# A causal mask, a bias and a table multiply moved between engines in an attention kernel on one Trainium2 core

## The chip, the core and the metric

The kernel runs on one core of a Trainium2 chip. The core has five engines that run their own instruction queues side by side and meet only at semaphores: TensorE (PE in the profile; its weight loads are PEld), VectorE (DVE), ScalarE (ACT), GpSimd (POOL) and SyncE (SP, which issues the transfers here). The metric is device time in microseconds, lower is better.

## What is computed

The inputs are 4 sequences of 1,024 tokens with 128 features. The program normalises them, modulates them, runs a causal attention of 16 heads of 64 with a relative position term, adds the result through a gate, normalises again, and runs a two-layer local attention with feed-forward parts. The change lies in the causal attention. Cut to what matters:

```python
q, k, v = jnp.einsum('bsx,xAnh->Abnsh', input, w)
q = q + q_bias[:, None, :]
a = jnp.einsum('bnqh,bnkh->bnqk', q, k) * h ** (-0.5)
emb = jnp.einsum('sf,fnh->nsh', sins, positional * FREQS ** (-0.5))
pos_scores = jnp.einsum('bnqh,nvh->bnqv', q, emb) * h ** (-0.5)
a = a + relative_causal(pos_scores)
mask = jnp.tril(jnp.ones((s, s), dtype=bool))
a = jax.nn.softmax(jnp.where(mask, a, NEG_INF), axis=-1)
o = jnp.einsum('bnqk,bnkh->bqnh', a, v).reshape(b, s, n * h)
```

The position term is folded into the product of q and k: q is widened to 128 rows (64 of the head, 64 made of sines and cosines), k likewise, and one multiplication with a table `qa` of 128 x 1024 gives the rows of q their scales and angles.

## The kernel before

`add_attention` (from line 374) works through 64 heads, written out one after the other: 4 groups of heads, in each the 4 sequences, in each a slot of 4 heads (`SLOT`). `n` is the number of a head, `e` is 0 for even heads and 1 for odd ones.

Numbers are kept as a high part and a low part, so that products come near full precision. For q: TensorE projects half a sequence into the bank `g0` (`project`, L501, `u` = 0 and 1), VectorE adds the bias and multiplies by the table in one instruction (`take_q`, L745 to 749) into `qf`, GpSimd makes the high part and the low part (`split_q`, L843 to 848). For k and v: ScalarE takes the high part and VectorE the low part (`take`, `take_k`, `take_v`), at the steps 2 and 3.

A head has four steps, `u` = 0 to 3. In each, two blocks of 128 queries are worked on, one long in the banks `scA` and one short in `scB` (`PAIRED`: tiles 6 and 0, 7 and 1, 4 and 2, 5 and 3; a tile t has t + 1 blocks of 128 keys). For each:

1. TensorE: `scores` (L518): three matmuls for each chunk of 512 keys, and then one more, L526, that adds the mask of the diagonal block: the mask `nat` is loaded as weights and multiplied by an identity.
2. VectorE: `maximum` (L772): the negated maximum of the row, a reduction of the whole block in PSUM.
3. ScalarE: `exp` (L680): the exponential into `p32`, with the row's sum as a second result in `den`.
4. TensorE: `turn` (L529): transposes blocks of `p32` into the banks `turned`.
5. ScalarE: `high_parts` (L693), out of `turned` into `ph`; VectorE: `low_parts` (L783), the rest into `pl`. Each step has two or three such loads (`l`).
6. TensorE: `outputs` (L542): the product with v into the bank `po`; at step 0 for the tiles 2 to 5 of the head before, at step 2 for the tiles 0, 1, 6 and 7 of its own. It waits on `pl_ready`, which counts the low parts.
7. ScalarE: `take_out` copies `po` to `oh` and `ol`; GpSimd adds them (`combine`, L850). VectorE makes the reciprocals of the sums (`reciprocal`, L791, at step 3); SP stores them to memory and loads them back broadcast over rows (`reciprocals`, L458: L461 and L464); GpSimd multiplies by them (`normalise`, L856). At step 3 of an even head and at step 1 of an odd one TensorE multiplies by the output weights (`product`, L554) and VectorE adds that to `X` (`add_product`, L766).

Everything is ordered by hand. The scores of step u + 1 are made during step u. TensorE's order in an even step: projection, scores A, scores B, `outputs`, two loads of transposes. In an odd one: scores A, projection, scores B, first transposes, product if there is one, the other transposes. VectorE's order in an even step: maximum A, maximum B, projection's part, low parts; in an odd one:

```python
next_maximum(n, u, 0)
projected(u)
next_maximum(n, u, 1)
if has_product(h, u):
    add_product(...)
if u == NP4 - 1:
    reciprocal(n, e)
for l in loads(u):
    low_parts(n, u, l)
```

ScalarE's order in an even step: projection's part, exp A, exp B, high parts, `take_out`; in an odd one: projection's part, exp A, first high parts, exp B, the other high parts. GpSimd does, for each head: both halves of `split_q` for the next head, `combine`, `normalise`.

Of the kernel before, what the change touches and what calls it, by code (L numbers as in the profile page):

```python
# [6 lines left out]
F32R = mybir.dt.float32r  # L7
BF16 = mybir.dt.bfloat16
ALU = mybir.AluOpType
ACT = mybir.ActivationFunctionType  # L10
# [3 lines left out]
P = 128  # L14
# [4 lines left out]
CH = 512  # L19
# [27 lines left out]
def add_mod_and_weights(nc, m, i, scratch):  # L47

    with ExitStack() as ctx:
# [74 lines left out]
        def _(dve):  # L124
# [21 lines left out]
            dve.tensor_copy(m.identb[:, :], m.ident[:, :])  # L146
            dve.tensor_copy(m.sel[:, :, :], sel32[:, :, :])
            dve.tensor_copy(m.nat[:, :], masks[:, 0:P])
            dve.tensor_copy(m.identr[:, :], m.ident[:, :])
            for k in range(2):  # L150
                part = masks[:, P + P * k:2 * P + P * k].unsqueeze(1).broadcast_to([P, LH // 2, P])
                dve.tensor_copy(m.lmask[:, k, :].rearrange("p (q w) -> p q w", w=P), part)
# [221 lines left out]
def add_attention(nc, m, i, scratch, dinv):  # L374
# [5 lines left out]
    with ExitStack() as ctx:  # L380
# [22 lines left out]
        wv_in = sem("wv_in")  # L403
        wo_in = [sem("woA_in"), sem("woB_in")]
        g0_ready, o_ready, added = sem("g0_ready"), sem("o_ready"), sem("added")
        qf_ready, qh_ready, ql_ready = sem("qf_ready"), sem("qh_ready"), sem("ql_ready")
        kh_ready, kl_ready = sem("kh_ready"), sem("kl_ready")
        vh_ready, vl_ready = sem("vh_ready"), sem("vl_ready")
        sc_ready = [sem("scA_ready"), sem("scB_ready")]
        mx_ready = [sem("mxA_ready"), sem("mxB_ready")]  # L410
        exp_done = [sem("expA_done"), sem("expB_done")]
        pt_ready, ph_ready, pl_ready = sem("pt_ready"), sem("ph_ready"), sem("pl_ready")
# [18 lines left out]
        def loads(u):  # L431
            return [l for w, l in LOADS if w == u]
# [59 lines left out]

        @block.tensor
        def _(pe):
            def three(out, w_hi, w_lo, x_hi, x_lo, stop=True):

                pe.matmul(out, w_hi, x_hi, start=True, stop=False)  # L497
                pe.matmul(out, w_hi, x_lo, start=False, stop=False)  # L498
                return pe.matmul(out, w_lo, x_hi, start=False, stop=stop)  # L499

            def project(bank, what, c, e, p, b):  # L501

# [15 lines left out]
            def scores(u, s, qs, ks):  # L518

                t = PAIRED[u][s]  # L520
                rows = slice(P * t, P * t + P)
                for k0 in range(0, P * (t + 1), CH):
                    k = slice(k0, min(k0 + CH, P * (t + 1)))
                    mm = three(sc[s][:, k], qh[qs][:, rows], ql[qs][:, rows], kh[ks][:, k], kl[ks][:, k],
                               k.stop < rows.stop)
                mm = pe.matmul(sc[s][:, rows], m.identr[:, :], m.nat[:, :], start=False, stop=True)  # L526
                mm.then_inc(sc_ready[s], 1)

            def turn(n, u, l):  # L529
# [136 lines left out]
        def _(act):  # L666
            def take(src, count, what, c, p, r):
# [7 lines left out]
                elif what == "v":  # L675
                    act.activation(v[r][:, 2 * c:2 * c + 2, :, 0, :],
                                   src[:, :].rearrange("p (t h d) -> p t h d", t=2, h=SLOT), ACT.Copy, scale=QKV_C)\
                       .then_inc(vh_ready, 1)

            def exp(n, u, s, e):  # L680
                t = PAIRED[u][s]
                w = P * (t + 1)
                act.wait_ge(mx_ready[s], NP4 * n + u + 1)
                act.activation(p32[s][u % 2][:, 0:w], sc[s][:, 0:w], ACT.Exp, bias=nm[:, s, u % 2:u % 2 + 1],  # L684
                               accum_out=den[:, e, t:t + 1]).then_inc(exp_done[s], 1)

            def next_exp(n, u, s, e):
                if u < NP4 - 1:
                    exp(n, u + 1, s, e)
                else:  # L690
                    exp(n + 1, 0, s, 1 - e)
# [14 lines left out]
                ins.then_inc(out_taken, 1)  # L706

            for k, (what, c) in enumerate(FIRST):
                if what != "q":
                    take(first_bank[k % 4], k, what, c, 0, 0)  # L710
            for s in range(2):
                exp(0, 0, s, 0)
            for group in range(PAIRS // 2):
                for r in range(B):
                    it = B * group + r
                    for h in range(SLOT):
                        n, e = SLOT * it + h, h % 2

                        def projected(u):
                            what, c = projection(h, u)  # L720
                            if what != "q":
                                take(g0, len(FIRST) + NP4 * n + u, what, c, 1 - h // 2, 1 - r % 2)

                        for u in range(NP4):
                            projected(u)
                            next_exp(n, u, 0, e)
                            if u % 2 == 0:
                                next_exp(n, u, 1, e)
                                for l in loads(u):
                                    high_parts(n, u, l)  # L730
                                if u == 0:
                                    take_out(2 * n + 1, slice(1, 3), 1 - e)
                                else:
                                    act.wait_ge(ot_ready, n + 2)
                                    take_out(2 * n + 2, slice(0, 4, 3), e)
                            else:
                                high_parts(n, u, 0)
                                next_exp(n, u, 1, e)
                                for l in loads(u)[1:]:
                                    high_parts(n, u, l)  # L740
            take_out(2 * HEADS + 1, slice(1, 3), 1)

        @block.vector
        def _(dve):
            def take_q(src, count, c, head):  # L745
                x = slice(CH * c, CH * c + CH)
                dve.wait_ge(g0_ready, count + 1)
                dve.scalar_tensor_tensor(out=qf[:, 1 - c, :], in0=src[:, :], scalar=m.bias[:, bass.ds(head, 1)],  # L748
                                         in1=qa[:, x], op0=ALU.add, op1=ALU.mult).then_inc(qf_ready, 1)

            def take_k(src, c, p, pairs):
                x = slice(CH * c, CH * c + CH)
                for h in range(2):
# [18 lines left out]
            def maximum(n, u, s):  # L772
                w = P * (PAIRED[u][s] + 1)
                dve.wait_ge(sc_ready[s], NP4 * n + u + 1)
                dve.tensor_reduce(nm[:, s, u % 2:u % 2 + 1], sc[s][:, 0:w], AX.X, ALU.max, negate=True).then_inc(mx_ready[s], 1)  # L775

            def next_maximum(n, u, s):
# [18 lines left out]
                dve.reciprocal(rcp[:, e, :], den[:, e, :]).then_inc(rcp_ready, 1)  # L796

            for k, (what, c) in enumerate(FIRST):
                if what == "q":
                    take_q(first_bank[k % 4], k, c, 0)  # L800
                elif what == "k":
                    take_k(first_bank[k % 4], c, 0, 0)
                else:
                    take_v(first_bank[k % 4], c, 0, 0)
            for s in range(2):
                maximum(0, 0, s)
            for group in range(PAIRS // 2):
                for r in range(B):
                    it = B * group + r
                    now, later = group, group if r < B - 1 else (group + 1) % (PAIRS // 2)  # L810
                    for h in range(SLOT):
                        n, g, e = SLOT * it + h, 2 * it + h // 2, h % 2

                        def projected(u):
                            what, c = projection(h, u)
                            if what == "q":
                                dve.wait_ge(ql_ready, 2 * n + 2 - c)
                                take_q(g0, len(FIRST) + NP4 * n + u, c, SLOT * now + h + 1 if h < 3 else SLOT * later)
                            elif what == "k":
                                take_k(g0, c, 1 - h // 2, g + 1)  # L820
                            else:
                                take_v(g0, c, 1 - r % 2, it + 1)

                        for u in range(NP4):
                            next_maximum(n, u, 0)
                            if u % 2 == 0:
                                next_maximum(n, u, 1)
                                projected(u)
                            else:
                                projected(u)  # L830
                                next_maximum(n, u, 1)
                                if has_product(h, u):
                                    add_product(po, 2 * g + e, e, (r - 1) % B if h < 2 else r)
                                if u == NP4 - 1:
                                    reciprocal(n, e)
                            for l in loads(u):
                                low_parts(n, u, l)
            add_product(po, HEADS, 0, B - 1)
            add_product(g0, HEADS + 1, 1, B - 1)

        @block.gpsimd
        def _(pool):
            def split_q(count, c, qs):  # L843
                x = slice(CH * c, CH * c + CH)
                pool.wait_ge(qf_ready, count + 1)
                pool.tensor_tensor(qh[qs][:, x], qf[:, 1 - c, :], a.zero[:, :].broadcast_to([P, CH]), ALU.add).then_inc(qh_ready, 1)  # L846
                pool.wait_ge(qh_ready, count + 1)
                pool.tensor_tensor(ql[qs][:, x], qf[:, 1 - c, :], qh[qs][:, x].bitcast(F32), ALU.subtract).then_inc(ql_ready, 1)  # L848
# [665 lines left out]
def build(nc, i, scratch, dinv, out):  # L1514
    with ExitStack() as ctx:
# [2 lines left out]
        m.X = sb("X", [P, B * S])  # L1518
        m.ident = sb("ident", [P, P])
        m.identb = sb("identb", [P, P], BF16)  # L1520
        m.nat = sb("nat", [P, P], F32R)
        m.identr = sb("identr", [P, P], F32R)
        m.mean = sb("mean", [P, P])
        m.oneh = sb("oneh", [P, 8, 8])
        m.sel = sb("sel", [8, 8, P], F32R)
# [77 lines left out]
```

## Time and profile before

| | |
|---|---|
| median of 3 runs | 2279.81 us (2278.75 to 2279.95) |
| profiled execution, its own time | 2277.82 us |
| its span, from the first instruction to the last | 2276.0 us |
| TensorE, matmuls | 2093.1 us busy, 92% of the span |
| VectorE | 1758.9 us, 77% |
| ScalarE | 1633.2 us, 72% |
| GpSimd | 1003.0 us, 44% |
| the causal attention | from about 84 to 1383 us of the span |

A busy time is the time in which an engine had at least one instruction at work. Instructions of one engine overlap a little, so durations can't be added up without care: the distance from one start to the next tells more. In a timeline a row is: start, duration, engine, line, operation, result <- inputs, shapes, count, and in brackets the idle time of that engine ahead of it and what ended it.

### The profile page before, as it was taken

To read this page: it belongs to the slowest core of one execution; us is meant where nothing else is said; L and a number is where in the kernel's file an instruction comes from. 1 tells how busy PE (TensorE), PEld (TensorE's weight loads), DVE (VectorE), ACT (ScalarE), POOL (GpSimd) and SP (SyncE) were. 2 spreads that over 40 slices of the span, in tenths; PEclk is the share of its full clock that TensorE was granted. 3 is DMA by queue.
4 is the path that set the end of the run, shared out by engine and by line. 5 is a ranking of instruction groups with operands and counts; after the bars stand their busy time and mean duration, and the time that the engine had idled before them with its cause. 6 is when DMAs were issued, how large, how long until landed. Compare 5 with 4: busy or idle time off the path is not lost. (4 is left out here: it accounts for less than half of the span.)

```text
span 2276.0 us, 42708 instructions
## 1 busy us (share of the span) xinstructions
PE 2093.1 (92%) x15799; PEld 1750.9 (77%) x15863; DVE 1758.9 (77%) x2965; ACT 1633.2 (72%) x4051; POOL 1003.0 (44%) x690
## 2 busy tenths in 40 slices
PE   5699999999999999999999995799998789999877
PEld 2599999999989999999999981577775457777634
DVE  3777777777787778777777874899995569999656
ACT  2477777777777777777777772599996349999832
POOL 3444444444444444444444444355552115555410
PEclk9799999999999999999999996799999899999989
DMA  5010001100011110011000012011110001111000
GB/s 180 20 18 15 11 15 27 23 16 15 15 20 24 17 15 15 15 27 23 15 12 15 20 29 102 19 32 32 30 29 13 0 14 30 30 29 34 18 1 37
DMA packets 96220, 59.91 MB, mean 26 GB/s; under 512 B 71202, under 2 KB 79820, under 8 KB 95444
## 3 DMA queue, kind: packets, MB, share of 16 engines
q1 hardware_dynamic: 96020, 57.25, 10.7%
q8 instruction: 125, 2.05, 0.5%
q14 instruction: 75, 0.61, 0.2%
HBM read 34.16 MB, written 6.55 MB: 18 GB/s over the span
## 5 line engine op out<-in xcount | busy, mean ns | idle before, releaser
L788 DVE TENSOR_TENSOR plA<-turned,phA 128x512 fp32r<-128x512 f32 (+3 forms) x512 | 285.2, 583 | 243.5 <-ACT phA L698 243.2
L846 POOL TENSOR_TENSOR qh<-qf,zero 128x512 fp32r<-128x512 f32 x130 | 135.1, 1039 | 619.5 <-DVE qf L748 619.5
L684 ACT ACTIVATE p32A<-scA,nm 128x896 f32<-128x896 f32 (+3 forms) x257 | 245.6, 956 | 223.5 <-DVE nm L775 222.7
L698 ACT ACTIVATE phA<-turned 128x512 fp32r<-128x512 f32 (+3 forms) x512 | 251.0, 516 | 70.3 <-PE turned L538 70.3
L775 DVE TENSOR_REDUCE nm<-scA 128x1 f32<-128x896 f32 (+3 forms) x257 | 261.2, 1016 | 9.2 <-PE scA L526 9.2
L538 PE MATMUL turned<-ident,p32A 128*128 128x128 f32 x1664 | 243.9, 275 | 0.0
L1151 ACT ACTIVATE pb_l<-s_ps_l,nm_l,r_l 128x128 f32<-128x128 f32 x512 | 228.6, 468 | 13.2 <-DVE nm_l L1294 11.0
L550 PE MATMUL po<-phA,vhl 128*128 128x256 f32 (+1 forms) x902 | 220.5, 282 | 0.0
L1339 POOL TENSOR_TENSOR pb_l<-pb_l,rs_l 128x512 f32<-128x512 f32 x128 | 160.3, 1252 | 128.8 <-DVE rs_l L1300 128.8
L551 PE MATMUL po<-plA,vhl 128*128 128x256 f32 (+1 forms) x902 | 213.5, 282 | 0.0
L538 PEld LDWEIGHTS turned<-ident,p32A 128*128 128x128 f32 x1664 | 181.4, 141 | 16.9 <-issue 16.9
L497 PE MATMUL scA<-kh,qh 128*128 128x512 f32 (+3 forms) x514 | 191.9, 373 | 1.1 <-ACT p32A L684 1.1
L1351 POOL TENSOR_TENSOR t_l<-qk_l,tab_of 128x512 f32<-128x512 f32 x64 | 83.2, 1300 | 238.3 <-DVE t_l L1275 152.2
L498 PE MATMUL scA<-kl,qh 128*128 128x512 f32 (+3 forms) x514 | 184.0, 358 | 0.0
L499 PE MATMUL scA<-kh,ql 128*128 128x512 f32 (+3 forms) x514 | 183.6, 357 | 0.0
L860 POOL TENSOR_TENSOR ot<-oh,rb 64x1024 f32<-64x1024 f32 x65 | 154.9, 2383 | 43.7 <-DMA rb<-denominators 42.1
L848 POOL TENSOR_TENSOR ql<-qf,qh 128x512 fp32r<-128x512 f32 x130 | 168.4, 1296 | 10.2
L551 PEld LDWEIGHTS po<-plA,vhl 128*128 128x128 f32 x902 | 172.9, 192 | 0.0
L550 PEld LDWEIGHTS po<-phA,vhl 128*128 128x128 f32 x902 | 172.2, 191 | 0.0
L1069 PE MATMUL s_ps_l<-kT_l,qT_l 64*64 64x128 f32 x2048 | 143.1, 280 | 24.0 <-issue 19.0
L854 POOL TENSOR_TENSOR oh<-oh,ol 64x1024 f32<-64x1024 f32 x65 | 155.3, 2390 | 15.3 <-ACT ol L705 10.3
L1069 PEld LDWEIGHTS s_ps_l<-kT_l,qT_l 64*64 64x64 f32 x2048 | 111.5, 135 | 35.6 <-issue 35.6
(215 smaller groups left out, 6272.4 us busy)
## 6 DMA issues: line engine op xcount, KB each, us to landing
rb<-denominators SPq DMA_DIRECT2D x64, 256.0 KB, 4.3
vs_l<-v_l SPq DMA_DIRECT2D x126, 128.0 KB, 2.3
split_weights<-whl SPq DMA_DIRECT2D x2, 2048.0 KB, 7.0
wts<-split_weights SPq DMA_DIRECT2D x10, 384.0 KB, 4.1
X<-in_xT_dram SPq DMA_DIRECT2D x1, 2048.0 KB
tab_of<-in_rot_dram SPq DMA_DIRECT2D x2, 1024.0 KB
out_dram<-X SPq DMA_DIRECT2D x4, 512.0 KB
w<-in_qkv_dram SPq DMA_DIRECT2D x1, 1536.0 KB, 7.5
```

The costliest lines, as they stand in the source:

```text
L497: pe.matmul(out, w_hi, x_hi, start=True, stop=False)
L498: pe.matmul(out, w_hi, x_lo, start=False, stop=False)
L499: return pe.matmul(out, w_lo, x_hi, start=False, stop=stop)
L538: mm = pe.transpose(turned[l][:, P * (at + j - j0):P * (at + j - j0) + P], src[:, P * j:P * j + P], m.ident[:, :])
L550: pe.matmul(po[:, to], w, ph[b][:, j, cols], start=(j == 0), stop=False)
L551: mm = pe.matmul(po[:, to], w, pl[b][:, j, cols], start=False, stop=(j == t + 1))
L684: act.activation(p32[s][u % 2][:, 0:w], sc[s][:, 0:w], ACT.Exp, bias=nm[:, s, u % 2:u % 2 + 1], accum_out=den[:, e, t:t + 1]).then_inc(exp ...
L698: act.activation(half_block(ph, t, j0, j1), src, ACT.Copy).then_inc(ph_ready, 1)
L775: dve.tensor_reduce(nm[:, s, u % 2:u % 2 + 1], sc[s][:, 0:w], AX.X, ALU.max, negate=True).then_inc(mx_ready[s], 1)
L788: dve.tensor_tensor(half_block(pl, t, j0, j1), src, half_block(ph, t, j0, j1).bitcast(F32), ALU.subtract).then_inc(pl_ready, 1)
L1069: mm = pe.matmul(s_ps[64 * win:64 * win + 64, e, P * q:P * q + P], qT[rows, q, 64 * win:64 * win + 64], kT[rows, q, P * x + 64 * win:P * x ...
L1151: ins = act.activation(pb[:, e, q, :], s_ps[:, e, P * q:P * q + P], ACT.Exp, bias=nm[:, e, q:q + 1], scale=r[:, t % X, h:h + 1], accum_out ...
```

## The change

Four things change in `add_attention`, with what they need around them:

- The mask matmul L526 is gone. Ahead of each maximum VectorE adds the mask to the diagonal block in PSUM, in place, and waits for its own result (`masked`). `nat` is an fp32 tile now; the copy of the identity, `identr`, is gone.
- `take_q` moves from VectorE to ScalarE and only adds the bias. GpSimd multiplies by the table, in place, ahead of its two other instructions on each half.
- ScalarE's order in odd steps: exp B stands behind the second load of high parts.
- VectorE's order in step 3: the reciprocal stands behind the low parts.

```diff
-            dve.tensor_copy(m.identr[:, :], m.ident[:, :])
...
-            def three(out, w_hi, w_lo, x_hi, x_lo, stop=True):
+            def three(out, w_hi, w_lo, x_hi, x_lo):
...
-                return pe.matmul(out, w_lo, x_hi, start=False, stop=stop)
+                return pe.matmul(out, w_lo, x_hi, start=False, stop=True)
...
-                    mm = three(sc[s][:, k], qh[qs][:, rows], ql[qs][:, rows], kh[ks][:, k], kl[ks][:, k],
-                               k.stop < rows.stop)
-                mm = pe.matmul(sc[s][:, rows], m.identr[:, :], m.nat[:, :], start=False, stop=True)
+                    mm = three(sc[s][:, k], qh[qs][:, rows], ql[qs][:, rows], kh[ks][:, k], kl[ks][:, k])
                 mm.then_inc(sc_ready[s], 1)
...
+            def take_q(src, count, c, head):
+                act.wait_ge(g0_ready, count + 1)
+                act.activation(qf[:, 1 - c, :], src[:, :], ACT.Identity, bias=m.bias[:, head:head + 1]).then_inc(qf_ready, 1)
...
-                            if what != "q":
+                            if what == "q":
+                                act.wait_ge(ql_ready, 2 * n + 2 - c)
+                                take_q(g0, len(FIRST) + NP4 * n + u, c, SLOT * now + h + 1 if h < 3 else SLOT * later)
+                            else:
                                 take(g0, len(FIRST) + NP4 * n + u, what, c, 1 - h // 2, 1 - r % 2)
...
                                 high_parts(n, u, 0)
+                                high_parts(n, u, 1)
                                 next_exp(n, u, 1, e)
-                                for l in loads(u)[1:]:
-                                    high_parts(n, u, l)
+                                high_parts(n, u, 2)
...
-            def take_q(src, count, c, head):
-                x = slice(CH * c, CH * c + CH)
-                dve.wait_ge(g0_ready, count + 1)
-                dve.scalar_tensor_tensor(out=qf[:, 1 - c, :], in0=src[:, :], scalar=m.bias[:, bass.ds(head, 1)],
-                                         in1=qa[:, x], op0=ALU.add, op1=ALU.mult).then_inc(qf_ready, 1)
...
                 dve.wait_ge(sc_ready[s], NP4 * n + u + 1)
+                dve.tensor_tensor(sc[s][:, w - P:w], sc[s][:, w - P:w], m.nat[:, :], ALU.add).then_inc(masked[s], 1)
+                dve.wait_ge(masked[s], NP4 * n + u + 1)
                 dve.tensor_reduce(nm[:, s, u % 2:u % 2 + 1], sc[s][:, 0:w], AX.X, ALU.max, negate=True).then_inc(mx_ready[s], 1)
...
-                                if u == NP4 - 1:
-                                    reciprocal(n, e)
                             for l in loads(u):
                                 low_parts(n, u, l)
+                            if u == NP4 - 1:
+                                reciprocal(n, e)
...
                 pool.wait_ge(qf_ready, count + 1)
+                pool.tensor_tensor(qf[:, 1 - c, :], qf[:, 1 - c, :], qa[:, x], ALU.mult).then_inc(qm_ready, 1)
+                pool.wait_ge(qm_ready, count + 1)
                 pool.tensor_tensor(qh[qs][:, x], qf[:, 1 - c, :], a.zero[:, :].broadcast_to([P, CH]), ALU.add).then_inc(qh_ready, 1)
...
-        m.nat = sb("nat", [P, P], F32R)
-        m.identr = sb("identr", [P, P], F32R)
+        m.nat = sb("nat", [P, P])
```

The first two projections of q, ahead of the first head, move in the same way.

## Rows read from the trace of the kernel before

**Rows 1.** Stretches: length; busy PE, PEld, DVE, ACT, POOL; granted clock; DMA share; GB/s.

```profile
500.00:1000.00 500.00, 500.00 (x3456) 454.16 (x3455) 392.42 (x684) 377.55 (x885) 240.39 (x153) 1.00 0.11 17
```

**Rows 2.** Timeline: last low part (DVE) ahead of `outputs`, and its first matmul (PE).

```profile
593.01 0.33 PE L550 MATMUL po<-phB,vhl 128*128 128x256 f32 x1
...
602.06 0.41 DVE L788 TENSOR_TENSOR plB<-turned,phB 128x256 fp32r<-128x256 f32 x1
603.29 0.33 PE L550 MATMUL po<-phB,vhl 128*128 128x256 f32 x1
...
612.39 0.41 DVE L788 TENSOR_TENSOR plA<-turned,phA 128x256 fp32r<-128x256 f32 x1
612.89 0.35 PE L550 MATMUL po<-phB,vhl 128*128 128x256 f32 x1
...
621.73 0.41 DVE L788 TENSOR_TENSOR plB<-turned,phB 128x256 fp32r<-128x256 f32 x1
622.30 0.33 PE L550 MATMUL po<-phB,vhl 128*128 128x256 f32 x1
...
632.10 0.41 DVE L788 TENSOR_TENSOR plA<-turned,phA 128x256 fp32r<-128x256 f32 x1
632.62 0.34 PE L550 MATMUL po<-phB,vhl 128*128 128x256 f32 x1
```

**Rows 3.** Timeline of PE around a mask matmul.

```profile
602.42 0.22 PE L526 MATMUL scA<-nat,identr 128*128 128x128 f32 x1
602.48 0.45 PE L497 MATMUL scB<-kh,qh 128*128 128x512 f32 x1
602.77 0.39 PE L498 MATMUL scB<-kl,qh 128*128 128x512 f32 x1
```

**Rows 4.** Groups by line, shapes apart: count | busy us, mean ns | idle before.

```profile
L788 DVE TENSOR_TENSOR plB<-turned,phB 128x128 fp32r<-128x128 f32 x64 | 18.1, 282 | 0.0
...
L748 DVE SCALAR_TENSOR_TENSOR qf<-g,bias,qa 128x512 f32<-128x512 f32 x129 | 95.8, 742 | 5.9 <-PE g L499 5.9
...
L684 ACT ACTIVATE p32B<-scB,nm 128x512 f32<-128x512 f32 x64 | 43.5, 679 | 0.0
...
L848 POOL TENSOR_TENSOR ql<-qf,qh 128x512 fp32r<-128x512 f32 x130 | 168.4, 1296 | 10.2
```

**Rows 5.** Timeline of DVE in the first layer norm: an instruction and one that needs it.

```profile
64.83 0.68 DVE L236 TENSOR_TENSOR ln_dev<-ln_dev,ln_rb 128x512 f32<-128x512 f32 x1
65.54 0.55 DVE L239 TENSOR_SCALAR ln_dev<-ln_dev,mod 128x512 f32<-128x512 f32 x1
```

**Rows 6.** Timeline of DVE: low parts that waited, in steps 3 and 1.

```profile
610.94 0.69 DVE L788 TENSOR_TENSOR plA<-turned,phA 128x512 fp32r<-128x512 f32 x1 [0.52 <-ACT phA L698]
611.78 0.69 DVE L788 TENSOR_TENSOR plB<-turned,phB 128x512 fp32r<-128x512 f32 x1
...
621.12 0.69 DVE L788 TENSOR_TENSOR plA<-turned,phA 128x512 fp32r<-128x512 f32 x1 [0.36 <-ACT phA L698]
```

**Rows 7.** Timeline of ACT in step 0 of the even head.

```profile
613.97 1.12 ACT L684 ACTIVATE p32A<-scA,nm 128x1024 f32<-128x1024 f32 x1 [1.95 <-DVE nm L775]
...
615.92 0.98 ACT L698 ACTIVATE phA<-turned 128x512 fp32r<-128x512 f32 x2 [0.29 <-PE turned L538]
```

**Rows 8.** Stretches, columns as in rows 1: the low parts of steps 2 and 3.

```profile
625.96:632.51 6.55, 6.55 (x38) 5.39 (x38) 6.37 (x13) 5.45 (x13) 1.35 (x1) 1.00 0.08 3
```

**Rows 9.** From reciprocal to product: timeline, SP's own waits, the page's DMA issues.

```profile
610.23 0.19 DVE L796 RECIPROCAL rcp<-den 128x8 f32<-128x8 f32 x1
...
624.92 2.39 POOL L860 TENSOR_TENSOR ot<-oh,rb 64x1024 f32<-64x1024 f32 x1 [0.66 <-DMA rb<-denominators]
...
628.45 1.02 PE L556 MATMUL po<-ot,wo 128*128 128x512 f32 x2
...
SPq L464 <- DMA denominators<-rcp: 529.3, 58, 10.6
...
rb<-denominators SPq DMA_DIRECT2D x64, 256.0 KB, 4.3
```

More of the change, by code:

```diff
@@ L405, in add_attention @@
         g0_ready, o_ready, added = sem("g0_ready"), sem("o_ready"), sem("added")
-        qf_ready, qh_ready, ql_ready = sem("qf_ready"), sem("qh_ready"), sem("ql_ready")
+        qf_ready, qm_ready, qh_ready, ql_ready = sem("qf_ready"), sem("qm_ready"), sem("qh_ready"), sem("ql_ready")
         kh_ready, kl_ready = sem("kh_ready"), sem("kl_ready")
@@ L409, in add_attention @@
         sc_ready = [sem("scA_ready"), sem("scB_ready")]
+        masked = [sem("maskedA"), sem("maskedB")]
         mx_ready = [sem("mxA_ready"), sem("mxB_ready")]
@@ L708, in _ @@
             for k, (what, c) in enumerate(FIRST):
-                if what != "q":
+                if what == "q":
+                    take_q(first_bank[k % 4], k, c, 0)
+                else:
                     take(first_bank[k % 4], k, what, c, 0, 0)
@@ L715, in _ @@
                     it = B * group + r
+                    now, later = group, group if r < B - 1 else (group + 1) % (PAIRS // 2)
                     for h in range(SLOT):
@@ L720, in projected @@
                             what, c = projection(h, u)
-                            if what != "q":
+                            if what == "q":
+                                act.wait_ge(ql_ready, 2 * n + 2 - c)
+                                take_q(g0, len(FIRST) + NP4 * n + u, c, SLOT * now + h + 1 if h < 3 else SLOT * later)
+                            else:
                                 take(g0, len(FIRST) + NP4 * n + u, what, c, 1 - h // 2, 1 - r % 2)
@@ L798, in _ @@
             for k, (what, c) in enumerate(FIRST):
-                if what == "q":
-                    take_q(first_bank[k % 4], k, c, 0)
-                elif what == "k":
+                if what == "k":
                     take_k(first_bank[k % 4], c, 0, 0)
-                else:
+                elif what == "v":
                     take_v(first_bank[k % 4], c, 0, 0)
@@ L809, in _ @@
                     it = B * group + r
-                    now, later = group, group if r < B - 1 else (group + 1) % (PAIRS // 2)
                     for h in range(SLOT):
@@ L815, in projected @@
                             what, c = projection(h, u)
[L816 to L819, printed above, removed]
+                            if what == "k":
                                 take_k(g0, c, 1 - h // 2, g + 1)
-                            else:
+                            elif what == "v":
                                 take_v(g0, c, 1 - r % 2, it + 1)
```

## The prediction

> **What bounds the kernel now.** I read first the busy time by stretch. In half a millisecond out of the middle of the attention TensorE is busy all the time, VectorE 78%, ScalarE 76%, GpSimd 48% [rows 1]. That makes TensorE look like the bound, and the change takes work off it. So I asked next whether TensorE alone sets the pace, in the order of time. A head has four steps; at the even ones TensorE does `outputs`, and these need the last low parts (L788) of the step before. I cut two heads at the starts of `outputs` (L550) and set the end of the last low part beside each [rows 2]. From start to start:
> - odd head, step 0 to 2: 593.01 to 603.29, 10.28 us. The last low part ends at 602.47, 0.82 early.
> - odd head's step 2 to even head's step 0: 9.60. It ends at 612.80, 0.09 early.
> - even head, step 0 to 2: 9.41. It ends at 622.14, 0.16 early.
> - even head's step 2 to odd head's step 0: 10.32. It ends at 632.51, 0.11 early.
>
> The sum is 39.61 us for two heads, 32 times in the kernel. The reader is to see that in three of the four stretches a second chain arrives together with TensorE: `outputs`, transposes, ScalarE's high parts, VectorE's low parts, VectorE's maximum, ScalarE's exponential, high parts, low parts, and `outputs` again. About 0.09 us from the last low part to the matmul is all that it needs, as [rows 2] show at 612.89. TensorE never waits, but the chain has no room. A term that leaves TensorE is therefore worth something only where the chain gets shorter too.
>
> **The mask on TensorE.** From a mask matmul to the next one it is 0.06 us, and that next one takes 0.45 where the one behind it, of the same size, takes 0.39: 0.12 us for each mask [rows 3]. There are (4 x 64 + 1) x 2 = 514, so 62 us at most, and 0.48 in each of the four stretches.
>
> **The mask on VectorE.** 128x128 from PSUM took 282 ns (L788's smallest form) [rows 4]. VectorE starts an instruction 0.08 us before the one in front has ended (611.78 + 0.69 against 612.39) [rows 2, 6], but where it waits for its own result it starts 0.03 after it (64.83 + 0.68 against 65.54) [rows 5]. Add and wait lengthen the queue by 0.28 - 0.08 + 0.11 = 0.31 us. No row shows VectorE writing PSUM: below, 0.20 (the wait costs nothing); above, 0.45, which is three fifths of the 742 ns of L748 [rows 4], an operation on four times the columns. I take 0.31, as L788 reads PSUM at the same width. The Trainium skill (VectorE: DVE Perf Modes, The DRAIN you can't avoid) says that a semaphore after each VectorE instruction adds nothing. By that the sum below would come to 2283. The trace disagrees by 0.11 us [rows 5].
>
> **Stretch by stretch.**
> *Odd head, step 0 to 2.* The low parts were 0.82 early, one q multiply leaves VectorE before them (0.74 [rows 4], 0.66 without the overlap) and two adds come (0.62). TensorE stays the bound: 10.28 - 0.48 = 9.80.
>
> *Odd step 2 to even step 0.* The add in front of scA's maximum delays the exponential and all high and low parts by 0.31; the add for scB falls in an idle time of 0.52 [rows 6]. exp B now stands behind the second high part, which VectorE waited for between 610.94 + 0.69 and 611.78: 0.15, with the overlap 0.23 [rows 6]. The reciprocal is out of the way but stood in the idle time. 9.60 + 0.31 - 0.23 = 9.68. TensorE needs 9.12 now; it waits for the rest.
>
> *Even head, step 0 to 2.* Of the add at its beginning about 0.04 gets through, since ScalarE idled 0.29 before the high parts [rows 7]. The one before the second maximum counts in full. The new order takes away the wait of 0.36 at 621.12 [rows 6], of which I take 0.33 (the third high part comes next). ScalarE's q bias costs as much as an exponential of this size with its bias column, 679 ns [rows 4]; in step 0 it falls in the 1.95 that ScalarE idles before the exponential [rows 7], in step 1, behind the two copies of `take_out`, it ends by my count just as the maximum does. Behind it is queued the exponential, which needs that maximum anyhow; its other wait, for GpSimd's low half of the head before, is long over. 0.07 of the 0.16 was slack. 9.41 + 0.04 + 0.31 - 0.33 - 0.07 = 9.36.
>
> *Even step 2 to odd step 0.* VectorE is busy for 6.37 of the 6.55 us from the low parts of step 2 to the end of those of step 3 [rows 8]: maximum, k's low parts, maximum, the product's sum, reciprocal. Two adds come (0.62), the reciprocal leaves (0.11), and the idle 0.18 with two lost overlaps (0.16) is swallowed: 10.32 + 0.17 = 10.49.
>
> **The moved reciprocal.** It is issued behind the last low part, so at the odd head's end it finishes not at 610.42 but 0.02 after the next `outputs`: 2.5 us later against them [rows 2, 9]. Behind it hang SP's two transfers: the denominators' landing is waited for 529.3 / 58 = 9.1 us, and the broadcast lands 4.3 us after its issue [rows 9]; with 0.4 for issues 13.8. Then comes GpSimd's normalise (2.39), which already waits for that transfer (0.66 at 624.92), and then TensorE's product at 628.45, which had 1.14 to spare [rows 9]. Now the product can't start before 0.02 + 13.8 + 0.06 + 2.39 = 16.3 after the even head's first `outputs`. From product to the odd head's `outputs` it was 4.17, less two masks 3.93: the two even stretches take 20.2, against 9.36 + 10.49 = 19.85 by VectorE. The transfers scatter (the longest wait is 10.6 [rows 9]), so I take 20.23 for the mean of the later of the two.
>
> **q's table on GpSimd.** One more multiply for each half, at L848's 1296 ns [rows 4]. Two of them put the sum of the output halves (`combine`) about 1.1 us later in a head, since the first half's bias comes earlier than before; the transfer above ends later still, so this is hidden. Were the cover gone, 1.1 would sit on 1.14 of slack.
>
> **Sum.** 9.80 + 9.68 + 20.23 = 39.71, against 39.61: 0.1 us x 32 = 3 us. The copy of the identity for the mask goes at the start, under other work. There two multiplies stand before the first scores: 2.6 at most, 2 after the earlier start of ScalarE. At the end nothing but that transfer is left for the last normalise to wait for, so the later reciprocal adds its 2.5. Together about 8 us: the profiled execution's 2277.8 would be 2286, and with its median 2 us above it, 2288.
>
> **Rivals.**
> 1. *The mask leaves TensorE and nothing else catches up* (faster). For it: TensorE busy 500 of 500 [rows 1]. Against it: three stretches end within 0.16 of VectorE's low parts [rows 2]. It decides where the low parts come 0.5 earlier than I place them. In full 62 less, plus the 4.5 at both ends: 2222; in part up to 2265. 0.17.
> 2. *The broadcast still arrives in time* (no change, or little faster). If the transfers take 13.1, half as far below their mean as the longest wait lies above it, the even stretches are VectorE's 19.85, and two heads take 39.33: 9 us less, 4.5 more, 2275; with some heads late up to 2284. 0.15.
> 3. *The add into PSUM costs 0.45.* It counts in the second stretch, twice in the third and twice in the fourth, 0.14 each. Then VectorE's 20.4 passes the transfer, and two heads take 40.0 to 40.3: 2298 to 2307. Its place is the VectorE queue of even heads; from 0.40 on it decides. 0.18.
>
> The forecast, 2280 to 2298, has 0.50.
>
> **How the numbers follow.** A measurement of this kernel can tell about 0.2%, 4.6 us, from no change: same is 2275 to 2284. Of the forecast I put 0.10 there and 0.40 above. Rival 1 is all faster; rival 2 is half faster (0.08) and half same (0.07); rival 3 is slower. Faster 0.25, same 0.17, slower 0.58. The range leaves out most of rival 1 and what a still dearer add would give: 2258 to 2310.
>
> **What would show it.** Right: TensorE's busy share in the attention falls to about 95%, its new idle time ends on VectorE's low parts (`outputs`) and on GpSimd's normalise (the product of even heads, about 1 us); the mask add near 0.28 us; a head pair of 39.7. Wrong: the product of even heads not waiting; `outputs` starting straight after a matmul in all stretches with a pair near 37.8 (rival 1); the add's row at 0.4 or its wait longer than 0.03 (rival 3).

## The result and the profile after

The changed kernel takes **2302.51 us** in the median of four runs (2300.12 to 2303.44), the kernel before 2279.28 beside it: a ratio of 1.0103, with a 95% interval of 1.0086 to 1.0121. It is 23 us slower. The profiled execution has a span of 2301.7 us, 25.6 more than that of before.

The half millisecond out of the middle of the attention, with the columns of [rows 1]:

```profile
500.00:1000.00 500.00, 482.89 (x3206) 426.69 (x3204) 409.44 (x820) 402.95 (x920) 299.05 (x200) 1.00 0.10 17
```

TensorE is busy 97% of it instead of all the time, and VectorE, ScalarE and GpSimd have more to do in a pair of heads: work was taken off the engine that looked like the bound, and the pair got longer. The waits of the attention (150 to 1340 us; total, times, longest) name the place, and SP's own say what stands behind it:

```profile
POOL ot L860 <- DMA rb<-denominators: 95.2, 60, 2.6
...
PE po L554 <- POOL ot L860: 18.7, 19, 1.8
...
PE po L554 <- issue: 13.0, 11, 2.0
```

```profile
SPq L464 <- DMA denominators<-rcp: 567.0, 60, 11.2
```

TensorE waits for the normalised outputs of the head before, ahead of the product (L554 now, L556 before), in all thirty even heads: 31.7 / 30 = 1.06 us each. GpSimd's normalise waits 95.2 / 60 = 1.6 us for SP's broadcast in every head. One pair of heads in order of time; the starts of `outputs` (L548 now) answer to [rows 2], the rest to [rows 9]:

```profile
662.01 0.41 DVE L792 TENSOR_TENSOR plA<-turned,phA 128x256 fp32r<-128x256 f32 x1
662.34 0.19 DVE L800 RECIPROCAL rcp<-den 128x8 f32<-128x8 f32 x1
662.48 0.39 PE L548 MATMUL po<-phB,vhl 128*128 128x256 f32 x1
662.56 0.36 SPq L461 DMA_DIRECT2D denominators<-rcp  x1
671.11 0.45 SPq L464 DMA_DIRECT2D rb<-denominators  x1
671.94 0.31 PE L548 MATMUL po<-phB,vhl 128*128 128x256 f32 x1
672.58 2.39 POOL L854 TENSOR_TENSOR oh<-oh,ol 64x1024 f32<-64x1024 f32 x1
676.28 2.37 POOL L860 TENSOR_TENSOR ot<-oh,rb 64x1024 f32<-64x1024 f32 x1 [1.31 <-DMA rb<-denominators]
678.70 1.12 PE L554 MATMUL po<-ot,wo 128*128 128x512 f32 x2 [0.70 <-POOL ot L860]
679.66 0.60 PE L536 MATMUL turned<-ident,p32B 128*128 128x128 f32 x4
682.77 0.28 PE L548 MATMUL po<-phB,vhl 128*128 128x256 f32 x1
692.65 0.28 PE L548 MATMUL po<-phB,vhl 128*128 128x256 f32 x1
702.26 0.39 PE L548 MATMUL po<-phB,vhl 128*128 128x256 f32 x1
```

The reader is to see one unbroken chain: reciprocal ready at 662.53, just after the even head's first `outputs`; the first transfer goes out at once, the second only 8.6 us later; normalise 5.2 after that; the product 0.05 after the end of normalise; `outputs` of the odd head 4.07 after the product. GpSimd's sum of the halves (L854) was over at 674.97, so its longer queue is not what is waited for. The pair shown is one of the shorter ones. From the first `outputs` (97.94 before, 99.21 now) to the last (1365.45 and 1384.51) there are 32 pairs in each trace: 39.61 us each before and 40.17 now, 17.8 us in all. The start gives 1.3 more, the last product 2.8 more, and 3.8 lies in the layers behind the attention, which the change doesn't touch: that part took between 894.8 and 901.2 us in the profiled executions of this study. So the profiled executions lie 25.6 us apart and the medians 23.2.

The mask add (two groups of the lines by shape: count | busy us, mean ns) and its neighbour in the timeline:

```profile
L777 DVE TENSOR_TENSOR scB<-scB,nat 128x128 f32<-128x128 f32 x257 | 74.8, 291 | 1.0
...
L777 DVE TENSOR_TENSOR scA<-scA,nat 128x128 f32<-128x128 f32 x257 | 74.6, 290 | 14.8 <-PE scA L499 11.4
```

```profile
692.15 0.30 DVE L777 TENSOR_TENSOR scA<-scA,nat 128x128 f32<-128x128 f32 x1
692.49 0.96 DVE L779 TENSOR_REDUCE nm<-scA 128x1 f32<-128x768 f32 x1
```

### The profile page after: what moved, and what is told of

Read it like the earlier page. It is cut to its first block and busy times, and to the rows that moved or that the text cites. A ratio compares the mean times of both kernels' runs of the same rounds, so it can differ in the third digit from the quotient of the medians.

```text
span 2301.7 us, 42387 instructions
## 1 busy us (share of the span) xinstructions
PE 2089.4 (91%) x15349; PEld 1698.9 (74%) x15349; DVE 1821.9 (79%) x3348; ACT 1715.5 (75%) x4181; POOL 1169.1 (51%) x820
## 5 line engine op out<-in xcount | busy, mean ns | idle before, releaser
L844 POOL TENSOR_TENSOR qf<-qf,qa 128x512 f32<-128x512 f32 x130 | 167.1, 1285 | 405.7 <-ACT qf L680 405.7
L700 ACT ACTIVATE phA<-turned 128x512 fp32r<-128x512 f32 (+3 forms) x512 | 245.5, 517 | 19.6 <-PE turned L536 19.6
L548 PE MATMUL po<-phA,vhl 128*128 128x256 f32 (+1 forms) x902 | 220.7, 282 | 0.0
L536 PEld LDWEIGHTS turned<-ident,p32A 128*128 128x128 f32 x1664 | 186.8, 141 | 19.1 <-issue 16.9
L548 PEld LDWEIGHTS po<-phA,vhl 128*128 128x128 f32 x902 | 172.6, 191 | 0.0
L854 POOL TENSOR_TENSOR oh<-oh,ol 64x1024 f32<-64x1024 f32 x65 | 155.4, 2391 | 13.5 <-ACT ol L707 8.5
```

Source lines behind the costliest of these rows:

```text
L536: mm = pe.transpose(turned[l][:, P * (at + j - j0):P * (at + j - j0) + P], src[:, P * j:P * j + P], m.ident[:, :])
L548: pe.matmul(po[:, to], w, ph[b][:, j, cols], start=(j == 0), stop=False)
L700: act.activation(half_block(ph, t, j0, j1), src, ACT.Copy).then_inc(ph_ready, 1)
```

## The experiments

**Theory 1** is the prediction's: the later reciprocal, with SP's two transfers behind it, holds the product of even heads. **Theory 2**: the adds in VectorE's queue are what is paid for. All results in one table; the four stretches are means over the some thirty pairs between 150 and 1340 us, in the order of [rows 2], and "pair" is first to last `outputs` divided by 32.

| kernel | us (median) | ratio to before, 95% | odd 0-2 | odd 2-even 0 | even 0-2 | even 2-odd 0 | pair |
|---|---|---|---|---|---|---|---|
| before | 2277.5 to 2279.3 | 1 | 10.28 | 9.60 | 9.42 | 10.32 | 39.61 |
| changed | 2302.51 | 1.0103 (1.0086-1.0121) | 9.88 | 9.62 | 9.46 | 11.22 | 40.17 |
| e1 reciprocal back | 2283.03 | 1.0023 (1.0013-1.0033) | 9.98 | 9.61 | 9.43 | 10.60 | 39.62 |
| e2 late reciprocal alone | 2303.96 | 1.0117 (1.0100-1.0134) | 10.28 | 9.61 | 9.42 | 11.08 | 40.36 |
| e3 mask alone | 2301.92 | 1.0108 (1.0091-1.0125) | 9.97 | 9.87 | 9.87 | 10.67 | 40.37 |
| e4 q alone | 2283.56 | 1.0030 (1.0019-1.0042) | 10.29 | 9.61 | 9.54 | 10.35 | 39.80 |
| e5 no mask | 2278.63 | 1.0007 (0.9998-1.0017) | 9.88 | 9.30 | 9.30 | 11.13 | 39.57 |
| e6 no mask, reciprocal back | 2245.93 | 0.9866 (0.9849-0.9882) | 9.98 | 9.30 | 9.30 | 10.01 | 38.58 |
| e7 reciprocal back, old order | 2301.65 | 1.0110 (1.0093-1.0126) | 9.97 | 9.86 | 9.69 | 10.67 | 40.19 |
| e8 mixed | 2266.58 | 0.9952 (0.9935-0.9969) | 10.08 | 9.54 | 9.41 | 10.15 | 39.18 |
| e9 mixed, more | 2260.83 | 0.9920 (0.9907-0.9934) | 10.08 | 9.38 | 9.35 | 10.15 | 38.96 |
| e10 mixed, most | 2254.80 | 0.9895 (0.9880-0.9910) | 9.98 | 9.38 | 9.35 | 10.16 | 38.86 |
| e11 mixed by a rule | 2250.28 | 0.9884 (0.9868-0.9901) | 9.97 | 9.38 | 9.25 | 10.13 | 38.73 |

**e1: the reciprocal back in its old place**, all else as changed.

```diff
+                                if u == NP4 - 1:
+                                    reciprocal(n, e)
                             for l in loads(u):
                                 low_parts(n, u, l)
-                            if u == NP4 - 1:
-                                reciprocal(n, e)
```

> The changed kernel with the reciprocal of the denominators back in front of the last low parts; masks and q stay as changed. Theory 1 (the later reciprocal sets the end of the even heads through its two transfers): the product of even heads no longer waits, the two even stretches fall from 20.7 us to 19.9-20.1, a pair of heads from 40.17 to about 39.5, and the last normalise comes 2.8 earlier: 2276 to 2286. Theory 2 (the price is the two adds in VectorE's queue): the reciprocal's 0.11 us stand in that queue again, the even stretches stay at 20.6 or more: 2300 to 2306.

2283.03, inside theory 1's interval. Against the kernel before, measured beside each, the changed kernel is 23.2 us slower and this one 5.5: some 18 us come back from moving one instruction of 0.19 us. In its timeline normalise no longer waits for the transfer, and the product starts without a wait:

```profile
626.00 2.40 POOL L860 TENSOR_TENSOR ot<-oh,rb 64x1024 f32<-64x1024 f32 x1
...
628.79 1.02 PE L554 MATMUL po<-ot,wo 128*128 128x512 f32 x2
```

Normalise ended 0.39 before that product. Theory 2 falls as the explanation of the whole. The two even stretches take 9.43 + 10.60 = 20.03, as theory 1 had them; the pair is 39.62, not the 39.5 that I expected: the last even stretch, 10.60, now ends 0.05 us after VectorE's low parts. So theory 2's price is there, as the next bound beneath the first.

**e2: the late reciprocal alone**, in the kernel before.

```diff
-                                if u == NP4 - 1:
-                                    reciprocal(n, e)
                             for l in loads(u):
                                 low_parts(n, u, l)
+                            if u == NP4 - 1:
+                                reciprocal(n, e)
```

> The kernel before with nothing changed but the reciprocal's place, behind the last low parts. Theory 1: the even stretches become 0.05 + 14.07 + 2.38 + 0.07 + 4.2 = 20.8 us instead of 19.73, so 1.05 x 32 + 2.8 more: about 2315 (2308 to 2321), with TensorE waiting about 1 us for the product of even heads. Theory 2: one instruction of 0.19 us moved on an engine that idles a fifth of the time: within 5 us of the kernel before.

2303.96: 26.5 us slower, as much as the whole change. Its waits show the broadcast late and TensorE waiting for the product 20 times in the 29 heads:

```profile
POOL ot L860 <- DMA rb<-denominators: 133.3, 59, 3.2
...
PE po L556 <- POOL ot L860: 9.9, 11, 1.2
...
PE po L556 <- issue: 6.3, 9, 1.3
```

The mechanism is as expected, the size 11 us short of it. The path from reciprocal to normalise was 13.80 us in the mean here, against 14.07 in the changed kernel, from which the expectation was worked out: 0.27 x 32 = 8.6 us. Why the same two transfers take 13.80, 13.83 (e5) and 14.07 us in three kernels stays open.

**e3: the mask alone on VectorE**, in the kernel before.

```diff
-                mm = pe.matmul(sc[s][:, rows], m.identr[:, :], m.nat[:, :], start=False, stop=True)
...
+                dve.tensor_tensor(sc[s][:, w - P:w], sc[s][:, w - P:w], m.nat[:, :], ALU.add).then_inc(masked[s], 1)
+                dve.wait_ge(masked[s], NP4 * n + u + 1)
```

> The kernel before with nothing changed but the mask: added by VectorE in PSUM, q's table still VectorE's, the reciprocal and ScalarE's order as before. Theory 1 (each add costs VectorE's chain 0.32 us where the chain is as late as TensorE): odd head 9.88 + 9.92, even head 9.75 + 10.7, a pair 40.25: 2300 (2290 to 2312), with outputs waiting for low parts in three of the four stretches and no wait for the product. Theory 2 (VectorE idles enough to take the adds for nothing): TensorE's gain lands, 2225 to 2270.

2301.92, within 2 us of the middle of the expectation. The waits (TensorE's weight loads first):

```profile
PEld po L548 <- DVE plB L788: 26.9, 58, 0.8
PEld po L548 <- DVE plA L788: 23.2, 59, 0.4
...
PE po L548 <- DVE plA L788: 11.2, 59, 0.2
...
PE po L548 <- DVE plB L788: 9.2, 29, 0.3
```

Now `outputs` waits for VectorE's low parts and the product for nobody. The add is the same 290 ns. So the mask's move by itself, without the late reciprocal, costs as much as the whole change too.

**e4: q alone** on ScalarE and GpSimd; masks, reciprocal and ScalarE's order as before.

```diff
-                dve.scalar_tensor_tensor(out=qf[:, 1 - c, :], in0=src[:, :], scalar=m.bias[:, bass.ds(head, 1)],
-                                         in1=qa[:, x], op0=ALU.add, op1=ALU.mult).then_inc(qf_ready, 1)
...
+                act.activation(qf[:, 1 - c, :], src[:, :], ACT.Identity, bias=m.bias[:, head:head + 1]).then_inc(qf_ready, 1)
...
+                pool.tensor_tensor(qf[:, 1 - c, :], qf[:, 1 - c, :], qa[:, x], ALU.mult).then_inc(qm_ready, 1)
+                pool.wait_ge(qm_ready, count + 1)
```

> The kernel before with nothing changed but q: bias on ScalarE, table on GpSimd; masks on TensorE, reciprocal and ScalarE's order as before. Theory 1: TensorE still has every one of its terms and sets the pace, a pair stays at 39.6, 1.3 us more ahead of the first scores: 2276 to 2284. Rival: GpSimd's 2.6 us more in a head make its sum of the halves late, and the product of even heads waits up to 0.3 us: up to 2290.

2283.56, 6.1 us slower. The time lies at the upper end of theory 1's interval, but its reason fails: the pair did not stay at 39.6, it took 39.80. The rival's place is wrong too: normalise ended 0.8 us before the product. Even 0-2 grew by 0.13 and ends 0.05 after VectorE's low parts; with 0.04 in the stretch behind it that is 0.17 x 32 = 5.4, and 1.0 came at the start. What lengthens the chain there was not tried alone: ScalarE's q bias (0.70 us) now stands in front of an exponential on the way to these low parts.

**e5 and e6: no mask at all**, with the reciprocal late and back. The causal mask inside the diagonal blocks is left out, so these tell of time alone.

```diff
-                dve.tensor_tensor(sc[s][:, w - P:w], sc[s][:, w - P:w], m.nat[:, :], ALU.add).then_inc(masked[s], 1)
-                dve.wait_ge(masked[s], NP4 * n + u + 1)
```

> The changed kernel, reciprocal late as changed, without the adds of the mask: the causal mask inside the diagonal blocks is left out on every engine. Theory 1 (the even heads hang on the reciprocal's transfers): the two even stretches stay at 20.6 to 20.7 us, only the odd head gains (9.85 + 9.2), a pair about 39.7: 2286 to 2292. Theory 2 (the adds on VectorE hold the changed kernel): a pair falls to 38.0 to 38.8: 2230 to 2258.

> The same without the adds, and the reciprocal back in front of the last low parts: the mask inside the diagonal blocks is left out. Theory 1: both holds are gone, TensorE alone sets the pace, 9.85 + 9.15 + 9.0 + 9.85 = 37.9 for a pair, up to 38.4 where GpSimd's later sum holds the product: 2222 to 2245. Theory 2 is the same here; a rival that neither adds nor transfers hold it but ScalarE does leaves a pair above 39.0: over 2258.

With the reciprocal late, taking every mask away leaves the even stretches at 9.30 + 11.13 = 20.43 us, against 20.68 with all the adds, and TensorE still waits for the product (e5's waits):

```profile
PE po L554 <- POOL ot L858: 17.2, 19, 2.0
...
PE po L554 <- issue: 11.0, 10, 2.0
```

With the reciprocal back, the same even stretches are 19.31 and the kernel 2245.93. So the reciprocal's place is worth 32.7 us where no mask stands in its way, and some 18 where the adds do (e1). e5 came out 7 us below its interval, again with the shorter transfers (13.83), and e6 0.9 us above its own. e6's window:

```profile
500.00:1000.00 500.00, 499.62 (x3345) 444.95 (x3344) 367.07 (x649) 417.56 (x961) 311.26 (x208) 1.00 0.11 19
```

TensorE is busy all the time; and still three stretches end 0.05 to 0.13 us after VectorE's low parts, and a pair takes 38.58 where I had counted 37.9 for TensorE alone. A busy share of 100% doesn't say that nothing else arrives at the same time.

**e7: reciprocal back and ScalarE's old order.**

```diff
                                 high_parts(n, u, 0)
-                                high_parts(n, u, 1)
                                 next_exp(n, u, 1, e)
-                                high_parts(n, u, 2)
+                                for l in loads(u)[1:]:
+                                    high_parts(n, u, l)
```

> The changed kernel with the reciprocal back and ScalarE's exponential of the second score tile again in front of the second high part in odd steps. Theory (the new order is worth 0.23 us in odd step 2 to even step 0 and 0.33 in even step 0 to 2): a pair 39.62 + 0.5 = 40.1 to 40.2, 2297 to 2303. Rival (ScalarE has room, the order is worth nothing): 2279 to 2285.

2301.65, in the expected interval: the new order is worth 18.6 us. Odd 2-even 0 loses 0.24 (I had 0.23), even 0-2 0.26 (0.33).

**e8 to e11: the mask where VectorE has room.** All four: as changed, reciprocal back, and a function says which tiles (head parity e, step u, score tile s) VectorE masks; the others are TensorE's again. Each run has one of the four lines below the `def`.

```diff
+        def on_dve(e, u, s):
+            return e == 1 and (u in (1, 2) or (u, s) == (3, 1))          # e8
+            return e == 1 and (u in (1, 2) or (u, s) == (3, 1)) or (e, u) == (0, 1)    # e9
+            return e == 1 and u > 0 or e == 0 and u == 1                 # e10
+            return u in (1, 3) or (e, u) == (1, 2)                       # e11
```

> The changed kernel with the reciprocal back, and VectorE adding the mask only for the odd head's step 2, its step 1 and the second tile of its step 3, where its queue had room; every other mask is TensorE's again. Theory: odd head 9.92 + 9.60, even head 9.43 + 10.15 to 10.25, a pair 39.1 to 39.2: 2263 to 2270. Rival (the stretches pass on what they gain, or the split costs what it brings): a pair of 39.5 or more, 2277 or more.

> As the mixed kernel e8, and VectorE adds the mask for the even head's step 1 too: TensorE is relieved of two masks in the stretch from odd step 2 to even step 0, where the low parts came 0.33 us early, and VectorE's two adds stand at the beginning of even step 0, where ScalarE waited before its high parts. Theory: 10.08 + 9.30 to 9.35 + 9.41 to 9.46 + 10.15, a pair 38.95 to 39.05: 2258 to 2264. Rival (the adds at the even head's beginning reach its low parts in full, 0.64 against 0.26 early): a pair of 39.3, 2268 to 2272.

> As e9, and VectorE adds the mask for both tiles of the odd head's step 3. Theory: odd step 0 to 2 gains 0.10 on TensorE, odd step 2 to even step 0 has 0.33 less 0.24 early and loses 0.23 to the add in front of the first maximum: a pair 39.05 to 39.15, 2261 to 2268, no better than e9. Rival (that add falls into idle time as the second one does): 38.85 to 38.95, 2255 to 2261.

> As e10, and VectorE adds the mask for both tiles of the even head's step 3 too, so that it now masks every tile of steps 1 and 3 and the odd head's step 2. Theory (an add at the beginning of an even step is free, because there ScalarE waits 0.7 us for transposes and VectorE 1.1 us for high parts): even step 0 to 2 loses 0.2 on TensorE and becomes 9.15, the rest stays, a pair 38.65: 2246 to 2251. Rival (the stretch behind it, which ends 0.06 us after VectorE's low parts, is held by VectorE from end to end and grows by 0.3 to 0.6): a pair 38.95 to 39.3, 2257 to 2270.

e8, e9 and e11 came out in their intervals; e10 was better than its theory and fell to its rival, 2254.80, 0.2 below that one's interval: the add in front of the first maximum of odd step 3 cost nothing. Where it stands, at the beginning of an even step, ScalarE is about to wait for transposes and VectorE for high parts. e11 was made on that reading, from these rows of e10's even step 2:

```profile
617.52 0.77 ACT L707 ACTIVATE phA<-turned 128x512 fp32r<-128x512 f32 x2 [0.71 <-PE turned L543]
...
618.15 0.89 DVE L804 TENSOR_TENSOR plA<-turned,phA 128x512 fp32r<-128x512 f32 x2 [1.13 <-ACT phA L707]
```

The stretch behind it did not grow (10.16 to 10.13), but even 0-2 fell by 0.10 only, not 0.20: it now ends 0.13 after the low parts. **e11 takes 2250.28 us, 1.2% less than the kernel before and by the two ratios 2.2% less than the changed one.**

## Why the prediction came out as it did

**Direction and cause: right.** Slower had 0.58, the time lies in the wide range (though not in the forecast's own 2280 to 2298), and the chain that it named (late reciprocal, two transfers, normalise, product of even heads) is shown by e1 and e2, each undoing or doing that one step. Rivals 1 and 2 are out: TensorE's gain did not land, and the broadcast was late in every even head.

**The number was 14 us low, and one term of the sum was mis-sized: "the two even stretches take 20.2"** (20.23 with the scatter). They took 20.68. By its own parts: the reciprocal finished 0.05 after `outputs` (0.02); from there to normalise 14.07 (13.8 + 0.06), between 13.41 and 14.98 in single heads; normalise 2.36 (2.39); the product began 0.07 after it (nothing was counted); from product to `outputs` 4.12 (3.93). The last two were mis-sized by method: a resource that is waited for costs the restart too (0.96 us from product to transposes at 678.70, against 0.86 at 628.45 [rows 9]), and one of the two masks taken off gives part of its time to the next stretch. Of the 0.45 missed, some 0.2 is the transfers and 0.2 the stretch from product to `outputs`; 0.45 x 32 = 14 us. That the two 14 agree is in part luck: execution against execution the forecast was 17 low (2303.4 against 2286), and of these 3.8 lie in the layers behind, for which the sum has no term.

**Rival 3 had the time but not the reason.** 2302.5 lies in the 2298 to 2307 that a dear add would have given; the add cost 290 ns and the maximum started 0.04 after its end (692.45 to 692.49), so 0.32 in all against my 0.31. A time alone would have confirmed the wrong story. The Trainium skill (VectorE: DVE Perf Modes, The TRN2 errata) has (N + 151) / 0.96 ns for an fp32 add of N columns; worked out for 128 columns this gives an estimate of 291 ns. The trace agrees, with 290 and 291 for the add in PSUM. By the rule of the Trainium skill that a semaphore adds nothing (VectorE: DVE Perf Modes, The DRAIN you can't avoid) the sum was 2283; the rows differ: without a wait VectorE starts 0.08 before the end of the one in front [rows 6], here 0.04 after it.

**The other stretches.** Odd 0-2: 9.88 against 9.80; TensorE's, as forecast. Odd 2-even 0: 9.62 against 9.68. Even 0-2: 9.46 against 9.36. The order was worth 0.24 and 0.26 (0.23 and 0.33), and the adds of odd 2-even 0 cost 0.26 where I had 0.31 (9.87 in e3 against 9.60). Even 2-odd 0 by VectorE alone was put at 10.49, with the reciprocal's 0.11 out of its queue; e1, where it stands in the queue again, has 10.60. Two smaller readings missed: the last low part needs 0.05 ahead of `outputs` where it is waited for (e1, e3), not 0.09; and TensorE's new idle time ends on the product and hardly on low parts: from 150 to 1340 us its weight loads waited 5.3 + 4.7 us for them, and no wait of its matmuls shows. The busy share is 97%, not 95%.

**q on GpSimd is hidden, q on ScalarE is not.** The sum of the halves ended 1.6 us in the mean before normalise could start, so GpSimd's extra 2.6 us per head cost nothing there. With the cover gone (e1) normalise starts straight behind that sum and still ends 0.39 before the product. ScalarE's bias I had at nothing, because it "ends by my count just as the maximum does"; with ScalarE's old order q's move costs 0.13 in that stretch (e4).

**Start and end.** 1.3 against 2 at the start. At the end the last product came 16.2 us after the last `outputs` instead of 13.4, so 2.8 against 2.5.

**Where the gain of 62 us went.** The parts don't add up: late reciprocal 26.5, mask 24.4, q 6.1 and the order -18.6 (e1 against e7) make 38, measured 23. Reciprocal and adds act on the same even stretches (in the kernel before 20.50 with the one and 20.54 with the other; in the changed one 20.43 with the late reciprocal alone, e5, 20.03 with the adds alone, e1, and 20.68 with both), and about the later of the two is paid, not the sum. The 0.25 between 20.43 and 20.68 is nearly all in the transfers (13.83 and 14.07). TensorE's relief is real, as e8 to e11 show, but only in stretches where neither chain stands beside it.

## What to carry to other kernels

An instruction whose result goes through transfers is placed by what waits at their end, not by its own length: 0.19 us put behind three others cost 26 us, because 14 us of transfers hung on it with 1.1 us to spare. When a term is taken off the busiest engine, find for each stretch of the period what arrives second; move the work only where that second chain has room (e11: the tiles masked at the beginning of an even step). And test each part alone: of four edits one was good, three were bad, and the total told neither which nor why.

## What the runs showed of the hardware

A 4 KB transfer can be the longest one. The denominators' write was waited for 567.0 / 60 = 9.5 us each time (longest 11.2); the 256 KB broadcast behind it lands 4.1 us after its issue. The Trainium skill (DMA: Bandwidth & Descriptors, Rules for kernel authors) says that a non-contiguous last dimension lowers to one descriptor per element. This write scatters 1,024 single values, and the trace agrees: 1,040 packets in the write issued at 662.56. But the packets on record fill little of the time. All lie in the first 1.6 us; in the 6.9 us after that, until SP goes on, the DMA engines have none on record (the columns of [rows 1], and the packets of the whole stretch):

```profile
662.56:664.20 1.64, 1.64 (x14) 1.64 (x15) 1.60 (x3) 0.18 (x1) 1.51 (x2) 1.00 0.29 3
664.20:671.11 6.91, 6.86 (x47) 6.07 (x45) 4.62 (x10) 6.84 (x17) 4.40 (x4) 1.00 0.00 0
...
DMA packets 1040, 0.00 MB, mean 0 GB/s; under 512 B 1040, under 2 KB 1040, under 8 KB 1040
```

What fills that time, no run shows. The Trainium skill (same page and section) advises to issue a transfer early and wait late; the trace agrees with the advice: issued 2.5 us later, it was late.

A short stall can cost twice, but need not. In one of the thirty even heads TensorE waited 1.85 us for the product (at 637.29), and the granted clock fell from 2.4 to 1.2 GHz behind it; in another it waited 1.96 us (at 840.32), and the clock stayed. The stretches, with the columns of [rows 1]:

```profile
600.00:634.00 34.00, 33.69 (x233) 30.44 (x233) 27.35 (x57) 27.26 (x63) 21.52 (x15) 1.00 0.11 17
638.90:641.00 2.10, 2.10 (x9) 1.81 (x8) 1.97 (x4) 1.22 (x4) 0.00 (x0) 0.50 0.00 0
643.00:646.00 3.00, 3.00 (x29) 3.00 (x28) 1.97 (x4) 1.60 (x5) 2.66 (x3) 1.00 0.00 0
...
842.00:844.30 2.30, 2.30 (x13) 1.90 (x12) 1.94 (x6) 1.70 (x5) 0.46 (x1) 1.00 0.00 0
```

With the clock low it took 5.67 us from the product to `outputs` instead of 4.08: 1.6 us on top of the wait. e5 shows both again: after a wait of 1.97 us (at 274.40) a granted clock of 0.50 from 275.5 to 278.5 and 5.67 us, after one of 1.99 (at 829.96) neither.
